# A graph layer on one core: three of eighty gathers per loop body as one-row transfers from two queues

## The chip, the cores and the metric

The kernel runs on one core of a Trainium2 chip. A core has five engines with queues of their own: TensorE (PE; its weight loads are shown as PEld), VectorE (DVE), ScalarE (ACT), GpSimd (POOL) and SyncE (SP, which here only waits and issues transfers). Transfers are carried out by 16 DMA engines, which all queues share. Engines wait for one another by semaphores. The metric is the device time of one execution in microseconds (us), from the first to the last instruction with what lies around it.

## The reference

There are 12,500 nodes with 64 features each (`x`) and 212,500 edges with a source, a destination and 64 features each; the edges come sorted by destination. For every edge the normalized features of its source are put beside the edge's own, multiplied by a 128x128 matrix and clipped at zero. These messages are averaged over the edges with the same destination, and a second layer gives the node's update:

```python
h = jnp.maximum(_layernorm(x, axis=-1), 0.0)          # y below
msg_in = jnp.concatenate([y[src], edge_x], axis=1)
msg = jax.nn.relu(msg_in @ W_pre + b_pre)
z_sum = jax.ops.segment_sum(msg, dst, num_segments=num)
deg = jax.ops.segment_sum(jnp.ones(dst.shape, msg.dtype), dst, num_segments=num)
z = z_sum / jnp.maximum(deg, 1.0)[:, None]
h = jax.nn.relu(z @ W_up + b_up) + y
x = x + jnp.where(deg[:, None] > 0, h, y)
```

All values are float32, the indices int32.

## The kernel before

**Head.** All nodes are normalized in SBUF and written to a table `h_table` in HBM (12,500 rows of 256 bytes). In the meantime the destinations are turned into places within a window of 64 nodes, one window per chunk.

**Chunks and steps.** A chunk is 512 edges, four tiles (`J = 4`) of 128. There are 415 chunks and a tail of 20 edges; five chunks (`U = 5`) make a step, so there are 83 steps. The first three steps stand in the head (their gathers for the first ten chunks read `x` itself, which is normalized in place). The other 80 steps run in loops of two steps, ten chunks, per pass: 40 passes on POOL and ACT, 38 on SP with two written out, and two loops of about half each on PE and DVE. Forty gathers make a pass, eighty four steps.

**A chunk's way.** Its 128x4x128 block `comb` has the sources' features in one half of each row and the edge's own in the other. A ring of ten such blocks (`RING = 10`) lets the loads run ahead.
- SP loads the edge half, one transfer per chunk (line 220), as soon as the chunk ten before it has been turned (the semaphore `turned`).
- POOL gathers the source half with four indirect transfers (`gather`, line 364), each with 128 indices out of `src_idx`, also behind `turned`.
- PE turns the four tiles (`turn`, line 514; it waits for all four gathers by `h_in` and the edge half by `edge_in`), ACT copies the result out of PSUM (`chunk`, line 448), PE multiplies by the matrix one chunk later (line 520), DVE clips (line 749), PE sums into the window by a one-hot matrix two chunks later (line 530), and DVE adds the window to the sums in SBUF (lines 762, 764; before them it loads the window's place into a register, line 753).
- Once per step ACT stages 150 finished nodes (`stage`, line 453), PE projects them, and DVE finishes them; SP loads their `x` and `h` (lines 277, 278) and stores the result (line 286).

**What sets the order.** Each engine's code is written out by hand, and each engine takes its own in order. At the start of a step SP waits until the last gather that reads the index buffer has landed (`load_next_idx`, line 265) and only then loads the indices for the next use of that buffer (line 216), after which it issues the step's five edge loads and the finishing step's transfers. POOL's loop closes at line 378; its only waits are for indices and for `turned`.

Of the kernel before, what the change touches and what calls it, by code (L numbers as in the profile page):

```python
# [5 lines left out]
def gnn_kernel(nc, x, src, dst, edge, W_pre, b_pre, W_up, b_up, out):  # L6
# [27 lines left out]
    BODIES = (STEPS - LAG) // 2  # L34
    assert LAG + 2 * BODIES == STEPS
    MIDDLE = BODIES // 2
    PAIRS = RAW // 2

# [15 lines left out]
    assert LOOP_FIN * FIN + EXTRA * 2 * NP == N and G_FIN * 2 * NP == N and LOOP_FIN == 2 * BODIES  # L54
# [21 lines left out]
    edge_chunks = edge[0:TAIL0, :].rearrange("(c p j) f -> c p j f", p=P, j=J)  # L76
    x_main = x[0:MAIN, :].rearrange("(p k) f -> p k f", k=NK)

    h_table = nc.dram_tensor("h_table", [N, D], f32)
    h_main = h_table[0:MAIN, :].rearrange("(p k) f -> p k f", k=NK)  # L80

    with ExitStack() as ctx:
# [43 lines left out]
        src_idx = [sb(f"src_idx{k}", [P, U, J], i32) for k in range(2)]  # L126
        onehot = [sb(f"onehot{k}", [P, J, WIN]) for k in range(U)]
# [54 lines left out]
        h_in = [sem(f"h_in{k}") for k in range(RING)]  # L182
        idx_loads_begun, gathers_begun = sem("idx_loads_begun"), sem("gathers_begun")
# [24 lines left out]
        def after_loop(e):  # L208
            return LOOP_FIN * FIN + e * 2 * NP

# [3 lines left out]
        def _(sp):  # L214
# [79 lines left out]
            for i in range(2):  # L294
                load_next_idx(LAG + 2 * i, 1, i + 1)
                for u in range(U):
                    load_next_edges(FIRST + RING * i + u, U + u)
                if i == 0:
                    load_more()
                else:  # L300
                    load_part(2 * i - 1, 1)
                load_next_idx(LAG + 2 * i + 1, 0, i + 2)
                for u in range(U):
                    load_next_edges(FIRST + RING * i + U + u, u)
                if i == 0:
                    load_part(0, 0)
                else:
                    store_result(0, 0)
                    load_next_part(2, 0)
            with sp.Fori(2, BODIES) as i:  # L310
                load_next_idx(2 * i + LAG, 1, i + 1)
                for u in range(U):
# [4 lines left out]
                for u in range(U):  # L317
# [12 lines left out]
            sp.wait_ge(stored[0], 16 * BODIES)  # L330
            sp.wait_ge(stored[1], 16 * BODIES)
# [18 lines left out]
        def _(pool):  # L350
# [27 lines left out]
            with pool.Fori(0, BODIES) as i:  # L378
                pool.wait_ge(idx_in[1], 16 * i + 32)
                for u in range(U):  # L380
                    pool.wait_ge(turned, RING * i + (FIRST + u - (RING - 1)))  # L381
                    gather(U + u, h_table, src_idx[1][:, u, :])
                pool.wait_ge(idx_in[0], 16 * i + 48)
                for u in range(U):
                    pool.wait_ge(turned, RING * i + (FIRST + U + u - (RING - 1)))  # L385
                    gather(u, h_table, src_idx[0][:, u, :])
# [23 lines left out]
        def _(act):  # L410
# [54 lines left out]
            with act.Fori(0, BODIES) as i:  # L465
                for u in range(RING):
                    chunk(RING * i + (FIRST + u), FIRST + u)
# [27 lines left out]
        def _(pe):  # L495
# [14 lines left out]
            def turn(n, k, uses):  # L510
                pe.wait_ge(edge_in[k], 16 * uses)
                pe.wait_ge(h_in[k], 16 * J * uses)
# [45 lines left out]
            def body(i):  # L558
                for u in range(RING):
                    n, k = RING * i + (FIRST + u), FIRST + u  # L560

                    turn(n, k % RING, i + (2 if u < U else 3))
                    multiply(n - 1, k - 1)
                    sum_window(n - 2, k - 2)
                    if u % U == 3:
                        pe.wait_ge(staged, 2 * i + (u // U + 1))
                        project(HALF)

            with pe.Fori(0, MIDDLE) as i:
                body(i)  # L570
# [48 lines left out]
        def _(dve):  # L619
# [114 lines left out]
            normalize(3)  # L734
            dve.wait_ge(rel_cols_done, 4)
# [73 lines left out]
            def body(i, first=False):  # L809
                for u in range(RING):  # L810
# [115 lines left out]
```

## Time and profile before

| | |
|---|---|
| median of three runs | 2117.6 us (2115.56 to 2118.87) |
| the profiled execution's own time | 2117.23 us |
| its span in the trace | 2115.1 us |
| busy share | POOL 75%, PE 68%, PEld 65%, DVE 46%, ACT 15% |
| chain that ended last | POOL 70%, issue 24% |
| gathers in the trace (line 364) | 1620 from the table, 40 from `x` |
| DMA, mean | 60 GB/s |

The profile is one execution, seen by the hardware profiler. The chain is followed back from the last instruction: at each step to what released it, or to the instruction before it on its engine; "issue" is time in which an engine waited for nothing that the profile shows. An engine name with a q behind it (SPq, ACTq) is the engine's sequencer, which waits, branches, computes on registers and issues transfers; that is not counted as busy. The time of a transfer's issue is the time that it holds the queue; it lands later.

### The profile page before, as it was taken

What the parts mean: (1) busy time and instruction counts of PE and PEld (TensorE: products, weight loads), DVE (VectorE), ACT (ScalarE), POOL (GpSimd) and SP (SyncE); (2) the same over time, 40 slices, a digit from 0 to 9 for tenths busy, and PEclk for the clock granted to TensorE, in tenths of its full rate; (3) what the DMA queues carried; (4) which work ended last, traced back from release to release, by engine and by line L of the source; (5) the groups of instructions that cost most, each with busy time, mean ns of one, the idle gap of its engine ahead of it and who ended that gap; (6) DMA issues with size and microseconds to landing.
All of it is one profiled execution on the core that took longest, in us unless ns stands there. A gap on an engine that the chain in (4) does not pass through costs nothing.

```text
span 2115.1 us, 33006 instructions
## 1 busy us (share of the span) xinstructions
PE 1433.5 (68%) x8994; PEld 1381.3 (65%) x8994; DVE 970.1 (46%) x2750; ACT 324.2 (15%) x587; POOL 1587.6 (75%) x1669
## 2 busy tenths in 40 slices
PE   1876666666767666776766767776666767676766
PEld 0866666666666666766656666676666667576666
DVE  6744444444444444444454444444444444444444
ACT  6411111111111111111111111111111111111111
POOL 7777777777777777777777777777777777777775
PEclk9877878787787777778677787777787787878777
DMA  6322333222222233322232223322222223332231
GB/s 174 86 56 56 60 63 59 56 56 55 56 56 56 56 58 63 60 56 56 56 56 56 56 56 60 64 58 55 56 56 56 56 56 57 62 61 56 56 58 22
DMA packets 370160, 127.05 MB, mean 60 GB/s; under 512 B 342210, under 2 KB 342476, under 8 KB 370060
## 3 DMA queue, kind: packets, MB, share of 16 engines
q1 hardware_dynamic: 316990, 72.34, 16.0%
q0 software_dynamic: 53152, 54.51, 14.6%
q8 instruction: 7, 0.11, 0.0%
q14 instruction: 11, 0.08, 0.0%
HBM read 120.30 MB, written 6.40 MB: 60 GB/s over the span
## 4 chain that ended last, share of the span: by engine, by line
POOL 70%; issue 24%; DVE 2%; POOLq 1%; PE 1%; ACT 1%; DMA 0%; DVEq 0%; SPq 0%; ACTq 0%
POOL comb L364 70%; ACT nodes L425 1%; DVE stats L637 1%; PE bank L520 1%; POOLq L362 0%; POOLq L385 0%; PE bank L530 0%; DMA nodes<-in_x_dram 0%; POOLq L378 0%; POOLq L381 0%; PE bank L514 0%; DMA comb<-h_table,src_idx 0%; DVE nodes L647 0%; DVE e_stats L637 0%; DVE acc L699 0%
## 5 line engine op out<-in xcount | busy, mean ns | idle before, releaser
L364 POOL DMA_INDIRECT comb<-h_table,src_idx x1620 | 1545.8, 954 | 495.4 <-issue 491.8
L514 PE MATMUL bank<-ident,comb 128*128 128x128 f32 x1660 | 340.9, 341 | 625.5 <-DMA comb<-h_table,src_idx 615.3
L749 DVE TENSOR_TENSOR msg<-bank,b_neg 128x512 f32<-128x512 f32 x415 | 286.9, 691 | 1000.2 <-PE bank L520 999.3
L514 PEld LDWEIGHTS bank<-ident,comb 128*128 128x128 f32 x1660 | 224.7, 172 | 674.2 <-issue 476.5
L520 PE MATMUL bank<-w_pre,comb_t 128*128 128x128 f32 x3320 | 635.3, 356 | 26.8 <-ACT comb_t L448 26.5
L520 PEld LDWEIGHTS bank<-w_pre,comb_t 128*128 128x128 f32 x3320 | 592.7, 267 | 28.7 <-issue 24.3
L530 PEld LDWEIGHTS bank<-onehot,msg 128*128 128x128 f32 x3320 | 563.3, 255 | 1.5 <-DVE msg L749 1.4
L530 PE MATMUL bank<-onehot,msg 128*128 128x64 f32 x3320 | 557.3, 327 | 1.0 <-DVE msg L749 1.0
L448 ACT ACTIVATE comb_t<-bank 128x512 f32<-128x512 f32 x415 | 247.6, 597 | 1743.4 <-PE bank L514 1743.3
L759 DVE TENSOR_REDUCE deg_win<-onehot 128x64 f32<-128x256 f32 x415 | 244.5, 589 | 58.2 <-issue 17.1
L742 DVE TENSOR_TENSOR onehot<-iota,rel_cols 128x256 f32<-128x256 f32 x415 | 176.4, 425 | 9.0 <-issue 8.9
L762 DVE TENSOR_TENSOR acc<-acc,bank 128x64 f32 x415 | 89.2, 215 | 35.7 <-PE bank L530 34.4
L764 DVE TENSOR_TENSOR acc<-acc,deg_win 128x64 f32 x415 | 94.2, 227 | 4.9 <-issue 0.3
L537 PE MATMUL bank<-w_up,sums 128*75 128x65 f32 x324 | 51.9, 252 | 2.7 <-ACT sums L453 2.7
L538 PE MATMUL bank<-b_last,sums 128*75 128x65 f32 x324 | 50.6, 247 | 0.0
L364 POOL DMA_INDIRECT comb<-in_x_dram,src_idx x40 | 39.9, 999 | 13.8 <-issue 11.9
L537 PEld LDWEIGHTS bank<-w_up,sums 128*75 128x75 f32 x324 | 40.7, 170 | 2.8 <-issue 2.8
L538 PEld LDWEIGHTS bank<-b_last,sums 128*75 128x75 f32 x324 | 39.4, 165 | 0.0
L453 ACT ACTIVATE sums<-acc 128x300 f32 (+1 forms) x81 | 36.4, 450 | 5.2 <-DVE acc L860 5.1
L774 DVE SCALAR_TENSOR_TENSOR upd<-bank,deg_inv 75x128 f32<-75x128 f32 (+1 forms) x82 | 23.5, 287 | 2.8
L778 DVE TENSOR_TENSOR res<-upd,xh 75x128 f32<-75x128 f32 x80 | 23.0, 287 | 2.8
L425 ACT ACTIVATE nodes<-nodes,shift,rstd 128x64 f32<-128x64 f32 x68 | 23.0, 426 | 3.3 <-DVE shift L667 3.3
(96 smaller groups left out, 151.3 us busy)
## 6 DMA issues: line engine op xcount, KB each, us to landing
comb<-in_edge_attr_dram SPq DMA_DIRECT2D x415, 128.0 KB, 2.8
comb<-h_table,src_idx POOLq DMA_INDIRECT x1620, 2.5
x_part<-in_x_dram SPq DMA_DIRECT2D x80, 37.5 KB
h_part<-h_table SPq DMA_DIRECT2D x80, 37.5 KB
out_dram<-res SPq DMA_DIRECT2D x80, 37.5 KB
nodes<-in_x_dram SPq DMA_DIRECT2D x3, 768.0 KB, 10.6
h_table<-nodes SPq DMA_DIRECT2D x3, 768.0 KB
src_idx<-in_src_dram SPq DMA_DIRECT2D x83, 10.0 KB
```

What stands on the lines that cost most here:

```text
L364: pool.indirect_dma_start(out=comb[k][:, j, 0:D], out_offset=None, in_=table[:, :], in_offset=bass.IndirectOffsetOnAxis(ap=index[:, j:j + ...
L448: act.activation(comb_t[k % 2][:, :, :], ps_t[k % 2][:, :].rearrange("p (j e) -> p j e", j=J), ACT.Copy).then_inc(evacuated, 1)
L514: last = pe.transpose(ps_t[k % 2][:, j * P:(j + 1) * P], comb[k][:, j, :], ident[:, :])
L520: last = pe.matmul(ps_m[k % 2][:, j * F:(j + 1) * F], comb_t[k % 2][:, j, :], w_pre[:, :], start=True, stop=True)
L530: last = pe.matmul(ps_w[k % 2][:, 0:WIN], msg[k % 2][:, j, :], onehot[k % U][:, j, :], start=(j == 0), stop=(j == J - 1))
L537: pe.matmul(o, sums[:, 0, q, 0:p], w_up[:, :], start=True, stop=False)
L538: last = pe.matmul(o, sums[:, 1, q, 0:p], b_last[:, :], start=False, stop=True)
L742: dve.tensor_tensor(onehot[k % U][:, :, :], iota[:, 0:WIN].unsqueeze(1).broadcast_to([P, J, WIN]), rel.unsqueeze(2).broadcast_to([P, J, WI ...
L749: dve.tensor_tensor(msg[k % 2][:, :, :], ps_m[k % 2][:, :].rearrange("p (j f) -> p j f", j=J), b_neg[:, :].unsqueeze(1).broadcast_to([P, J ...
L759: dve.tensor_reduce(deg_win[:, :], onehot[k % U][:, :, :].rearrange("p j w -> p w j"), AX.X, ALU.add).then_inc(deg_summed, 1)
L762: dve.tensor_tensor(z, z, ps_w[k % 2][:, 0:WIN], ALU.add).then_inc(added, 1)
L764: dve.tensor_tensor(deg, deg, deg_win[:, :], ALU.add).then_inc(deg_added, 1)
```

## The change

The loops now take four steps (20 chunks, `SC`) per pass, 20 bodies in all; body 0 is written out ahead of the loop on every engine, the last one too on ACT. In each body but the first, three chunks (places 3, 10 and 17 of the body, `ROW_U`) have only three of their four tiles gathered by POOL. The fourth tile of such a chunk, 128 rows, comes by 128 transfers of one row of 256 bytes each: 56 (partitions 0 to 55) are issued by SP and 72 by ACT. Each has its source address in a register.

The addresses are made in the head: SP loads the three chunks' sources of all bodies (`row_src`), DVE multiplies those of the fourth tile by 256 (`row_off`), and SP stores them to a table in HBM (`row_table`). In the loop SP loads one row of the table (128 offsets) per such tile into `row_at`, and both queues read 8 or 12 of them at a time into registers (`fetch_rows`, line 246 of the new code for the load, line 250 for the transfers).

The issues are spread over the body: SP issues a part after every chunk's edge load, beginning with the chunk itself; ACT issues a part after every chunk's copy, beginning with the copy of the chunk ten before (whose block is then free). Before such a chunk PE waits for the gathers and for both sets of rows.

```diff
-    BODIES = (STEPS - LAG) // 2
-    assert LAG + 2 * BODIES == STEPS
+    SB = 4
+    SC = SB * U
+    BODIES = (STEPS - LAG) // SB
+    assert LAG + SB * BODIES == STEPS and SC % RING == 0 and LAG % 2 == 1 and SB % 2 == 0
     MIDDLE = BODIES // 2
     PAIRS = RAW // 2
+    ROW_U = (3, 10, 17)
+    ROW_TILES = len(ROW_U)
+    ROW_J = J - 1
+    ROW_SP = 56
+    ROW_BY_SP, ROW_BY_ACT = 16 * ROW_SP, 16 * (P - ROW_SP)
...
+    def row_parts(first, past):
+        parts = {}
+        for r, (u, to) in enumerate(zip(ROW_U, ROW_U[1:] + (ROW_U[0] + SC,))):
+            cuts = [first + 4 * (q * ((past - first) // 4) // (to - u)) for q in range(to - u + 1)]
+            for q in range(to - u):
+                parts[(u + q) % SC] = (r, cuts[q], cuts[q + 1])
+        return parts
+    SP_PARTS, ACT_PARTS = row_parts(0, ROW_SP), row_parts(ROW_SP, P)
...
+    row_chunks = src[FIRST * CHUNK:TAIL0].rearrange("(i c e) -> i c e", i=BODIES, c=SC)[:, ROW_U[0]::ROW_U[1] - ROW_U[0], :]
...
+    row_table = nc.dram_tensor("row_table", [BODIES, ROW_TILES * P], i32)
+    h_bytes = h_table[:, :].rearrange("n f -> (n f)").bitcast(mybir.dt.uint8)
...
+        row_src = sb("row_src", [BODIES, ROW_TILES, CHUNK], i32)
+        row_off = sb("row_off", [BODIES, ROW_TILES, P], i32)
+        row_at = [sb(f"row_at{r}", [1, P], i32) for r in range(ROW_TILES)]
...
+        def fetch_rows(eng, kind, r, first, past, landed):
+            slot = (U + ROW_U[r]) % RING
+            offsets = nc.values_load_multi_w_load_instructions(
+                row_at[r][0:1, first:past], engines=[kind], min_val=0, max_val=(N - 1) * D * 4,
+                skip_runtime_bounds_check_because="the sources are nodes")[1]
+            for p, offset in zip(range(first, past), offsets):
+                eng.dma_start(comb[slot][p:p + 1, ROW_J, 0:D].bitcast(mybir.dt.uint8),
+                              h_bytes[bass.ds(offset, D * 4)].rearrange("(a b) -> a b", a=1)).then_inc(landed, 16)
...
+            sp.dma_start(row_src[:, :, :], row_chunks).then_inc(row_src_in, 16)
...
+            sp.wait_ge(row_off_made, 1)
+            sp.dma_start(row_table[:, :], row_off[:, :, :].rearrange("i r p -> i (r p)")).then_inc(row_table_stored, 16)
...
+            def load_rows_at(i, r):
+                if not isinstance(i, int) or i > 1:
+                    sp.wait_ge(rows_by_sp[r], ROW_BY_SP * (i - 1))
+                    sp.sem_inc(sp_rows_begun, 1)
+                    sp.wait_ge(rows_by_act[r], ROW_BY_ACT * (i - 1))
+                    sp.sem_inc(sp_rows_begun, 1)
+                sp.dma_start(row_at[r][:, :], row_table[bass.ds(i, 1), r * P:(r + 1) * P]).then_inc(row_at_in[r], 16)
+            def rows_part(i, u):
+                r, first, past = SP_PARTS[u]
+                of = i if u >= ROW_U[0] else i - 1
+                if not isinstance(of, int) or of > 0:
+                    if first == 0:
+                        sp.wait_ge(row_at_in[r], 16 * of)
+                        sp.sem_inc(sp_rows_begun, 1)
+                    fetch_rows(sp, mybir.EngineType.SP, r, first, past, rows_by_sp[r])
+            def load_body(i):
+                for t in range(SB):
+                    k = (LAG + t) % 2
+                    load_next_idx(SB * i + (LAG + t), k, SB // 2 * i + (LAG + t) // 2)
+                    for u in range(t * U, (t + 1) * U):
+                        if not isinstance(i, int) or i > 0:
+                            for r in range(ROW_TILES):
+                                if u == max(ROW_U[r] - 4, 0):
+                                    load_rows_at(i, r)
+                        load_next_edges(SC * i + (FIRST + u), (U + u) % RING)
+                        rows_part(i, u)
+                    if isinstance(i, int) and i == 0 and t < LAG:
+                        if t == 0:
+                            load_more()
+                        else:
+                            load_part(t - 1, k)
+                    else:
+                        store_result(SB * i + (t - LAG), k)
+                        load_next_part(SB * i + (t - 1), k)
+            load_body(0)
+            sp.wait_ge(row_table_stored, 16)
+            load_body(1)
             with sp.Fori(2, BODIES) as i:
-                load_next_idx(2 * i + LAG, 1, i + 1)
-                for u in range(U):
-                    load_next_edges(RING * i + (FIRST + u), U + u)
-                store_result(2 * i - 3, 1)
-                load_next_part(2 * i - 1, 1)
-                load_next_idx(2 * i + (LAG + 1), 0, i + 2)
-                for u in range(U):
-                    load_next_edges(RING * i + (FIRST + U + u), u)
-                store_result(2 * i - 2, 0)
-                load_next_part(2 * i, 0)
+                load_body(i)
+            for u in range(ROW_U[0]):
+                rows_part(BODIES, u)
...
-            def gather(k, table, index):
+            def gather(k, table, index, tiles=J):
                 pool.sem_inc(gathers_begun, 1)
-                for j in range(J):
+                for j in range(tiles):
...
+            def gather_body(i, with_rows):
+                for t in range(SB):
+                    k = (LAG + t) % 2
+                    pool.wait_ge(idx_in[k], 16 * (SB // 2) * i + 16 * ((LAG + t) // 2 + 1))
+                    for u in range(t * U, (t + 1) * U):
+                        pool.wait_ge(turned, SC * i + (FIRST + u - (RING - 1)))
+                        gather((U + u) % RING, h_table, src_idx[k][:, u % U, :], ROW_J if with_rows and u in ROW_U else J)
+            gather_body(0, False)
+            with pool.Fori(1, BODIES) as i:
+                gather_body(i, True)
...
+            def rows_part(i, u):
+                r, first, past = ACT_PARTS[(u + RING) % SC]
+                of = i + (u + RING - ROW_U[0]) // SC
+                if not isinstance(of, int) or 0 < of < BODIES:
+                    if first == ROW_SP:
+                        act.wait_ge(row_at_in[r], 16 * of)
+                        act.sem_inc(act_rows_begun, 1)
+                    fetch_rows(act, mybir.EngineType.Activation, r, first, past, rows_by_act[r])
+            def body(i):
+                for u in range(SC):
+                    chunk(SC * i + (FIRST + u), FIRST + u)
                     if u % U == 2:
 
-                        act.wait_ge(added, RING * i + (FIRST + u - 2))
-                        act.wait_ge(deg_added, RING * i + (FIRST + u - 2))
-                        stage((2 * i + u // U) * FIN, HALF)
+                        act.wait_ge(added, SC * i + (FIRST + u - 2))
+                        act.wait_ge(deg_added, SC * i + (FIRST + u - 2))
+                        stage((SB * i + u // U) * FIN, HALF)
+                    rows_part(i, u)
...
+            act.wait_ge(h_stored, 16 * (len(PIECES) + 1))
+            body(0)
+            with act.Fori(1, BODIES - 1) as i:
+                body(i)
+            body(BODIES - 1)
...
+                pe.wait_ge(h_in[k], 16 * J * uses if tiles is None else 16 * tiles)
...
+                    uses = SC // RING * i + (k // RING + 1)
+                    rows = [r for r in range(ROW_TILES) if (ROW_U[r] - u) % RING == 0]
+                    if rows and (not isinstance(i, int) or i > 0):
+                        r = rows[0]
+                        tiles = (SC // RING * J - 1) * i + (J * (k // RING + 1) + (0 if u >= ROW_U[r] else 1))
+                        if u == ROW_U[r]:
+                            pe.wait_ge(rows_by_sp[r], ROW_BY_SP * i)
+                            pe.wait_ge(rows_by_act[r], ROW_BY_ACT * i)
+                        turn(n, k % RING, uses, tiles)
+                    else:
+                        turn(n, k % RING, uses)
...
+            dve.wait_ge(row_src_in, 16)
+            dve.tensor_scalar(row_off[:, :, :], row_src[:, :, ROW_J::J], float(D * 4), None, ALU.mult
+                              ).then_inc(row_off_made, 1)
```

PE's, DVE's, ACT's and SP's loop bodies are else the old ones with indices for four steps; the counts that PE waits for at those ring places allow for one gather less per body.

On **POOL**, in the loop's body: `comb8` is the ring's block of the chunk at place 3, filled by four gathers before

```order
L364 DMA comb7<-h_table,src_idx1 128x64 [waits turned]
L364 DMA comb7<-h_table,src_idx1 128x64 x3
L381 REGISTER_ALU
L364 DMA comb8<-h_table,src_idx1 128x64 [waits turned]
L364 DMA comb8<-h_table,src_idx1 128x64 x3
L381 REGISTER_ALU
```

(the chunks for `comb7` and `comb8`) and now by three:

```order
L428 DMA comb7<-h_table,src_idx1 128x64 [waits turned]
L428 DMA comb7<-h_table,src_idx1 128x64 x3
L447 REGISTER_ALU
L428 DMA comb8<-h_table,src_idx1 128x64 [waits turned]
L428 DMA comb8<-h_table,src_idx1 128x64 x2
L447 REGISTER_ALU
L428 DMA comb9<-h_table,src_idx1 128x64 [waits turned]
L428 DMA comb9<-h_table,src_idx1 128x64 x3
L445 REGISTER_ALU
```

One gather fewer fills the ring's block 8; its neighbours are as before.

On **SP**, in the loop, from the edge load into `comb8` on. Before, the edge loads of a step follow one another, and the result and the finishing step's loads come behind them:

```order
L220 DMA comb8<-in_edge_attr_64_dram 128x4x64
L269 REGISTER_ALU
L220 ISA [waits turned]
L220 DMA comb9<-in_edge_attr_64_dram 128x4x64
L285 REGISTER_ALU
L286 ISA [waits res_ready]
L286 DMA out_0_dram<-res1 75x2x64
L277 ISA [waits xh_made]
```

Now, at the same place of the loop, a register load and eight one-row transfers stand behind each edge load (`row_at0` holds the offsets of the tile that goes into `comb8`):

```order
L262 DMA comb8<-in_edge_attr_64_dram 128x4x64
L354 REGISTER_ALU
L246 TENSOR_LOAD row_at0 [waits row_at_in0]
L250 DMA comb8<-h_table 1x256 x8
L312 REGISTER_ALU
L262 ISA [waits turned]
L262 DMA comb9<-in_edge_attr_64_dram 128x4x64
L246 TENSOR_LOAD row_at0
L250 DMA comb8<-h_table 1x256 x8
L330 REGISTER_ALU
```

Each edge load, and all that follows in the queue, has moved behind the rows ahead of it.

On **ACT**, in the loop, copies of chunks followed one another before:

```order
L448 ACTIVATE comb_t1<-bank1 128x512 [waits multiplied,turned]
L445 REGISTER_ALU
L448 ACTIVATE comb_t0<-bank0 128x512 [waits multiplied,turned]
L453 ISA [waits deg_added,added]
L453 ACTIVATE sums<-acc 128x4x75
```

Now a part of the rows stands between two copies; here the part after the copy of the chunk at place 13 of the body, the first one of the next body's first tile, which waits for its offsets (`row_at_in0`):

```order
L538 ISA
L246 TENSOR_LOAD row_at0 [waits row_at_in0]
L250 DMA comb8<-h_table 1x256 x8
L511 REGISTER_ALU
L514 ACTIVATE comb_t1<-bank1 128x512 [waits multiplied,turned]
L246 TENSOR_LOAD row_at0
L250 DMA comb8<-h_table 1x256 x12
L511 REGISTER_ALU
L514 ACTIVATE comb_t0<-bank0 128x512 [waits multiplied,turned]
```

The copy of the next chunk has moved behind a register load and eight or twelve transfers.

## Rows read from the trace of the kernel before

**Rows 1.** Page, chain that ended last: share of the span by engine, by line

```profile
POOL 70%; issue 24%; DVE 2%; POOLq 1%; PE 1%; ACT 1%; DMA 0%; DVEq 0%; SPq 0%; ACTq 0%
POOL comb L364 70%; ACT nodes L425 1%; DVE stats L637 1%; PE bank L520 1%; POOLq L362 0%; POOLq L385 0%; PE bank L530 0%; DMA nodes<-in_x_dram 0%; POOLq L378 0%; POOLq L381 0%; PE bank L514 0%; DMA comb<-h_table,src_idx 0%; DVE nodes L647 0%; DVE e_stats L637 0%; DVE acc L699 0%
```

**Rows 2.** Page, part 1: busy us, share of the span, instructions of each engine

```profile
PE 1433.5 (68%) x8994; PEld 1381.3 (65%) x8994; DVE 970.1 (46%) x2750; ACT 324.2 (15%) x587; POOL 1587.6 (75%) x1669
```

**Rows 3.** Waits: engine, line <- releaser: us in total, times, longest us

```profile
PE bank L514 <- DMA comb<-h_table,src_idx: 615.3, 379, 3.5
POOL comb L364 <- issue: 503.7, 1653, 0.3
...
POOL comb L364 <- PE bank L514: 1.5, 5, 0.3
```

**Rows 4.** Line 364, the gathers: duration ns min/median/max, first and last start; landing

```profile
L364 POOL DMA_INDIRECT comb<-h_table,src_idx x1620: 940/945/1232, 57.6 to 2095.8; - x180
...
DMA to landing us min/median/max: 2.3/2.5/4.0
```

**Rows 5.** Timeline of POOL: start us, us, instruction, [idle before <-releaser]

```profile
1001.22 0.94 POOL L364 DMA_INDIRECT comb<-h_table,src_idx  x1 [0.30 <-issue]
1002.47 0.94 POOL L364 DMA_INDIRECT comb<-h_table,src_idx  x1 [0.30 <-issue]
```

**Rows 6.** Line 378, branch of POOL's two-step loop: duration ns, first and last start

```profile
L378 POOLq COMPARE_BRANCH  x40: 40/45/50, 118.0 to 2081.6; - x40
```

**Rows 7.** Waits of SP's queue: us in total, times, longest us

```profile
SPq L265 <- DMA comb<-h_table,src_idx: 1456.4, 79, 19.8
```

**Rows 8.** Timeline of SP's queue, one step of five chunks: its first and last issue

```profile
1016.63 0.39 SPq L216 DMA_DIRECT2D src_idx<-in_src_dram  x1
...
1022.39 0.38 SPq L278 DMA_DIRECT2D h_part<-h_table  x1
```

**Rows 9.** Timeline of SP's queue, the head: one number, and 20-row transfers

```profile
15.13 0.29 SPq L242 DMA_DIRECT2D base_row<-in_dst_dram  x1
15.47 6.49 SPq L220 DMA_DIRECT2D comb<-in_edge_attr_dram  x8
...
23.61 0.37 SPq L249 DMA_DIRECT2D tail_src<-in_src_dram  x1
24.02 0.33 SPq L250 DMA_DIRECT2D tail_dst<-in_dst_dram  x1
```

**Rows 10.** SP's issues by line: duration ns min/median/max, first and last start

```profile
L216 SPq DMA_DIRECT2D src_idx<-in_src_dram x83: 389/400/696, 0.7 to 2047.8; - x83
...
L220 SPq DMA_DIRECT2D comb<-in_edge_attr_dram x415: 539/543/1722, 5.7 to 2051.7; - x139
...
L277 SPq DMA_DIRECT2D x_part<-in_x_dram x80: 335/336/627, 91.8 to 2054.1; - x80
...
L278 SPq DMA_DIRECT2D h_part<-h_table x80: 330/375/550, 92.5 to 2054.5; - x80
...
L286 SPq DMA_DIRECT2D out_dram<-res x80: 330/438/620, 138.3 to 2103.0; - x80
```

**Rows 11.** Register loads of one value, by line: duration ns min/median/max

```profile
L753 DVEq TENSOR_LOAD <-base_ok x415: 300/305/554, 58.4 to 2104.5; - x139
...
L394 POOLq TENSOR_LOAD <-n_outside x1: 504/504/504, 2082.8 to 2082.8; - x1
...
L329 SPq TENSOR_LOAD <-n_outside x1: 585/585/585, 2113.0 to 2113.0; - x1
```

**Rows 12.** ACT's copy of a chunk, line 448, and its queue's part, line 447

```profile
L448 ACT ACTIVATE comb_t<-bank x415: 577/597/637, 51.9 to 2099.1; 128x512 f32<-128x512 f32 x139
...
L447 ACTq EVENT_SEMAPHORE  x333: 17/17/17, 57.3 to 2096.0; - x167
```

**Rows 13.** Windows: us; busy of PE, PEld, DVE, ACT, POOL; clock, DMA share, GB/s

```profile
1000.00:1100.00 100.00, 67.19 (x412) 64.79 (x412) 45.74 (x124) 12.72 (x23) 75.93 (x80) 0.75 0.30 58
```

More of the change, by code:

```diff
@@ L33, in gnn_kernel @@
     FIRST = LAG * U
-    BODIES = (STEPS - LAG) // 2
-    assert LAG + 2 * BODIES == STEPS
+    SB = 4
+    SC = SB * U
+    BODIES = (STEPS - LAG) // SB
+    assert LAG + SB * BODIES == STEPS and SC % RING == 0 and LAG % 2 == 1 and SB % 2 == 0
     MIDDLE = BODIES // 2
     PAIRS = RAW // 2
+    ROW_U = (3, 10, 17)
[11 more added lines that the diff above has]
+    SP_PARTS, ACT_PARTS = row_parts(0, ROW_SP), row_parts(ROW_SP, P)
+    assert len(SP_PARTS) == SC and all((U + u) % RING not in (U - 1, RING - 1) for u in ROW_U)
     NK = N // P
@@ L53, in gnn_kernel @@
     G_FIN = N // (2 * NP)
-    assert LOOP_FIN * FIN + EXTRA * 2 * NP == N and G_FIN * 2 * NP == N and LOOP_FIN == 2 * BODIES
+    assert LOOP_FIN * FIN + EXTRA * 2 * NP == N and G_FIN * 2 * NP == N and LOOP_FIN == SB * BODIES
     C = D + 1
@@ L182, in gnn_kernel @@
         h_in = [sem(f"h_in{k}") for k in range(RING)]
+        row_src_in, row_off_made, row_table_stored = sem("row_src_in"), sem("row_off_made"), sem("row_table_stored")
+        row_at_in = [sem(f"row_at_in{r}") for r in range(ROW_TILES)]
+        rows_by_sp, rows_by_act = ([sem(f"rows_by_{name}{r}") for r in range(ROW_TILES)] for name in ("sp", "act"))
+        sp_rows_begun, act_rows_begun = sem("sp_rows_begun"), sem("act_rows_begun")
         idx_loads_begun, gathers_begun = sem("idx_loads_begun"), sem("gathers_begun")
@@ L377, in _ @@
                 gather(n % RING, h_table, src_idx[0][:, n % U, :])
[L378 to L386, printed above, removed]
+            def gather_body(i, with_rows):
[8 more added lines that the diff above has]
+                gather_body(i, True)
             pool.wait_ge(tail_in, 16 * 4)
@@ L508, in _, with turn @@
                 last.then_inc(rel_turned, 1)
[L510 removed]
+            def turn(n, k, uses, tiles=None):
                 pe.wait_ge(edge_in[k], 16 * uses)
[L512 removed]
+                pe.wait_ge(h_in[k], 16 * J * uses if tiles is None else 16 * tiles)
                 for j in range(J):
@@ L558, in body @@
             def body(i):
-                for u in range(RING):
-                    n, k = RING * i + (FIRST + u), FIRST + u
-                    turn(n, k % RING, i + (2 if u < U else 3))
+                for u in range(SC):
+                    n, k = SC * i + (FIRST + u), FIRST + u
+                    uses = SC // RING * i + (k // RING + 1)
[9 more added lines that the diff above has]
+                        turn(n, k % RING, uses)
                     multiply(n - 1, k - 1)
@@ L565, in body @@
                     if u % U == 3:
-                        pe.wait_ge(staged, 2 * i + (u // U + 1))
+                        pe.wait_ge(staged, SB * i + (u // U + 1))
                         project(HALF)
-            with pe.Fori(0, MIDDLE) as i:
+            body(0)
+            with pe.Fori(1, MIDDLE) as i:
                 body(i)
@@ L807, in _, with body @@
             dve.wait_ge(acc_zero, 2 + len(ZEROINGS))
-            def body(i, first=False):
-                for u in range(RING):
-                    n, k = RING * i + (FIRST + u), FIRST + u
+            def body(i):
+                for u in range(SC):
+                    n, k = SC * i + (FIRST + u), FIRST + u
                     one_hot(n, k)
@@ L815, in body @@
                     if u % U == 4:
-                        finish(2 * i + u // U, u // U, 1 if first else i + 1)
-            with dve.Fori(0, 1) as i:
-                body(i, True)
+                        t = u // U
+                        finish(SB * i + t, t % 2, SB // 2 * i + (t // 2 + 1))
+            body(0)
             with dve.Fori(1, MIDDLE) as i:
```

25 lines of the change are left out of this document (3 added, 22 removed).

## The prediction

> **What bounds the kernel now.** I read the page's chain first. POOL holds 70% of it, all of it in the gathers of line 364, and most of the 24% called issue is the gap between one gather and the next [rows 1]. The other engines have room: PE is busy 68% of the span, DVE 46%, ACT 15% [rows 2]. The table of waits says who is late. PE stood still for 615.3 us for gathers that had not landed. POOL in turn waited for PE's turned chunks only 5 times, 1.5 us in all; its 503.7 us of "issue" are 1653 gaps of at most 0.3 us behind its own gathers [rows 3]. So nothing but POOL's own queue sets the pace of the loop, and PE may fall several chunks behind (a ring of ten) before POOL feels it.
>
> The price of a gather comes from its line and from the loop's branch. One takes 0.945 us at the median and starts 1.25 us after the one before [rows 4, 5]. The branch of the two-step loop ran 40 times, first at 118.0 and last at 2081.6 us, so a pass of 40 gathers takes 1963.6 / 39 = 50.35 us: 1.259 us for each gather, slow ones included, and **100.7 us for the eighty of four steps** [rows 6].
>
> **Part 1: what leaves POOL.** The new loop has 20 bodies of four steps; body 0 keeps eighty gathers, the other 19 have 77. That is 57 gathers, and 57 x 1.259 = **71.7 us** if POOL stays the bound; a body then takes 96.9 us.
>
> **Part 2: what SP takes over.** SP slept 1456.4 us at line 265, where it waits for a step's last gather before it loads the next indices [rows 7]. What it does in a step runs from 1016.63 to 1022.77, 6.1 us [rows 8]; with some 0.15 us of register work ahead of it that is 25.2 us in four steps. Per body it now also issues 168 one-row transfers, 20 register loads (8 or 12 offsets each) and 3 loads of an offset row.
>
> *A row.* No row of before is a 256-byte transfer to one partition. The nearest is the single number of line 242: 0.293 us, the next issue 0.34 us after it [rows 9]. Above it stand the 20-row transfers of the head, up to 0.41 us from start to start [rows 9], and the 150 rows of line 277, 0.335 us in most cases [rows 10]. Below it I see no end but nought, since the head's transfers are slower than the loop's (line 277: 0.627 us at most, 0.335 at least). I take 0.34 us: 168 x 0.34 = 57.1 us. Ends: 0.25 and 0.41.
>
> *A register load.* DVE's load of one value takes 0.305 us at the median, in the loop; POOL's and SP's single ones at the end took 0.504 and 0.585 us [rows 11]. How it grows with 8 or 12 values no row shows. From below: as for one value, 0.3 us. From above: each value as long as a whole load. I take 0.5 us a load, SP's and POOL's rows being the nearest in engine: 10 us. The trace has one value per load and cannot decide between these. The Trainium skill, "Runtime: NRT & Kernel Launch", section "Instruction fetch mechanics", speaks against this change: it gives about 200 ns for each register even in bulk. That would be 33.6 us on SP where I put 10; it is a rival below.
>
> *Offset rows:* 3 x (0.34 + about 0.3 of waits and registers) = 1.9 us. Each waits for rows of a body earlier, landed long ago. **SP's sum: 25.2 + 57.1 + 10 + 1.9 = 94.2 us**, 2.7 under POOL's 96.9. The cover is thin. With the loads at 0.5, SP is hidden to 0.356 us a row, and breaks even with the old body at (100.7 - 37.1) / 168 = 0.379 us. Behind SP's row issues queue its edge loads, results, and the next step's indices, for which POOL waits; these may come up to a step late before that tells, so one stall costs nothing, only a sum over 96.9 does.
>
> **Part 3: what ACT takes over.** 216 rows x 0.34 = 73.4 us and 20 loads, 10 us. ACT's own 24 instructions run in the engine while its queue goes on (597 ns each, the queue's part of a wait is 17 ns [rows 12]); I put 0.15 us of queue time on each chunk and 0.5 us on each stage, 5 us. **Sum 88.4 us**, hidden too, even to 0.397 us a row. What stands behind these rows is the copy of the next chunk, for which PE's multiply waits: 8 or 12 rows and a load are 3.2 to 4.6 us, under the 4.84 us of a chunk. One wait is new and comes late: ACT wants the first offsets after its copy of chunk 13 of a body, while SP asks for that offset row only when the gather of chunk 14 has landed, and a load lands 2.5 us or so later. So ACT and PE will fall some 7 us behind the landings once (from the copy to the next landing about 3.6 us, an index issue 0.7, the load 2.5) and stay there. POOL does not wait for it, the ring holding nine further chunks of 4.84 us, and the last seven chunks issue no rows, so the lag is given back before the end. Price 0; without the ring it would be 7 us.
>
> **Part 4: the rest.** In the head: one load of sources, one small multiply on DVE (behind the last normalize, so not ahead of the table's store), one store. I allow 1.5 us. Traffic: 384 rows of 256 B in 97 us are 1 GB/s beside 58, DMA engines 30% busy [rows 13]. I allow 2 us for slower gathers. PE, DVE: the same work; their waits at the three row chunks are for rows issued at least two chunks ahead.
>
> **Sum.** The profiled execution took 2117.23 us (span 2115.1 and 2.1 around it), 0.4 from the runs' median of 2117.6. 2117.2 - 71.7 + 1.5 + 2 = **2049 us**.
>
> **Rivals.**
> 1. *The queues almost fill.* At 0.365 us a row SP needs 98.4 us, and gains 19 x 2.3 = 43 us: 2117 - 43 + 3 = 2077 us; anywhere from 2065 to 2113. For it: the margin of 2.7 us, and every ingredient is rounded from rows of the head. Against: the head's prices are high.
> 2. *Slower: SP's queue becomes the bound* as soon as 168 rows and 20 loads take over 73.6 us. At 0.41 us a row SP needs 106.0 us, 5.3 more than the old body: 2117 + 19 x 5.3 + 3 = 2221 us. With each register at a whole load's 0.305 us (168 x 0.305 + 20 x 0.05 = 52.2 in place of 10) SP needs 136.4 us: +678, 2798 us. For it: the head's 0.41 and a load whose growth nobody has seen. Against: SP's and POOL's 0.5 us are already dear for one value, DVE's is 0.3. By the page's 200 ns in the place of 0.305, the loads take 34.6 us and the time is 2464 us; the trace, with one value at 0.305, excludes neither.
> 3. *The two queues share what makes descriptors.* If an issue held a common generator for its whole 0.293 us, 384 rows (112.5 us) and SP's present issues (20 x 0.543, 4 x 0.40, 4 x 1.15 = 17.1 us [rows 10]) would take 130 us: +29 x 19, near 2670 us. Before, SP alone issues in this way, so nothing speaks for or against. The Trainium skill, "Perfetto Trace Analysis", section "DMA Instruction — HWDGE (DVE, Sync)", tells of one block that makes descriptors for more than one sequencer and is locked by one at a time; by it this rival's 2670 us is the dearest case.
> 4. *It does nothing:* the three gathers leave POOL for certain, so "same" is only SP landing by chance on 100.7 us (0.379 a row).
>
> **Chances.** Forecast (2042 to 2065) 0.48; rival 1 0.19; no change 0.05; rival 2 by the row's price (2122 to 2235) 0.15; rival 2 by the loads, or rival 3, 0.13. So faster 0.67, same 0.05, slower 0.28; "same" is within 0.2%, 4.2 us, about what three runs spread over 3.3 us can tell. The range 2040 to 2235 leaves out the dear cases above (0.13) and little below. The forecast's own range is 2042 to 2065.
>
> **What would show it.** POOL still 1.25 us from gather to gather, its loop's branch every 96.9 us, still in about 70% of the chain: part 1 right. SP's one-row issues 0.34 us from start to start, its wait for a step's last gather down from some 74 us per body (4 x 1456.4 / 79) to a few, but there: part 2. If that wait is gone and POOL waits for indices, SP is the bound. ACT's rows slower than SP's, or both slower while both issue: rival 3. The register load at 0.5 us, or growing with 8 and 12: it decides rival 2. PE waiting for rows instead of gathers, and POOL for turned chunks, would say that the lag of part 3 is not held by the ring. The forecast is wrong if a body is over 98 us, whatever the cause.

## The result: slower by 4.9%, and the profile after

The changed kernel takes 2221.4 us (median of 4 runs, 2219.9 to 2222.4); the kernel before, run beside it, 2118.2 us (2115.6 to 2118.9). The ratio is 1.0489, with an interval of 1.0471 to 1.0507. The prediction said 2049 us, faster, with 0.28 for slower.

The chain that ended last, from the page after; it answers to [rows 1]:

```profile
SPq 63%; issue 19%; PE 6%; POOL 5%; ACTq 2%; DVE 2%; DMA 1%; ACT 1%; DVEq 0%; POOLq 0%
SPq L250 32%; SPq L246 15%; SPq L262 9%; POOL comb L428 5%; PE bank L605 2%; PE bank L615 2%; ACTq L250 2%; PE bank L599 2%; SPq L258 1%; SPq L322 1%; SPq L331 1%; SPq L323 1%; DMA comb<-h_table 1%; ACT nodes L491 1%; SPq L346 1%
```

POOL went from 70% to 5%, and SP's queue from nothing to 63%. L250 is a one-row transfer, L246 a register load of offsets, L262 an edge load. The busy engines, beside [rows 2], do not show it, since issuing does not count as busy:

```profile
PE 1416.5 (64%) x8994; PEld 1348.4 (61%) x8994; DVE 966.4 (44%) x2751; ACT 323.9 (15%) x587; POOL 1531.7 (69%) x1612
```

The waits of POOL's gathers and of PE's turns (us in total, times, longest), beside [rows 3], turned round:

```profile
POOL comb L428 <- issue: 474.5, 1533, 1.6
...
PE bank L599 <- DMA comb<-h_table: 340.5, 57, 10.3
POOL comb L428 <- DMA src_idx<-in_src_dram: 149.6, 47, 5.6
...
POOL comb L428 <- PE bank L599: 28.6, 23, 5.3
```

POOL now waits 149.6 us for indices that SP issues late, and PE waits for rows (DMA comb<-h_table, three landings per body) where it waited for gathers. SP, which slept 1456.4 us in 79 waits [rows 7], has seven such waits left; the second row of its table is the edge loads' wait for a free buffer:

```profile
SPq L308 <- DMA comb<-h_table,src_idx: 74.1, 7, 20.0
SPq L262 <- PE bank L599: 23.6, 16, 5.1
```

The gathers and the loop branches of POOL, SP and ACT (duration ns min/median/max, first and last start); the first two answer to [rows 4, 6]:

```profile
L428 POOL DMA_INDIRECT comb<-h_table,src_idx x1563: 938/945/1392, 57.4 to 2183.3; - x196
```

```profile
L451 POOLq COMPARE_BRANCH  x19: 40/53/54, 264.8 to 2169.4; - x19
```

```profile
L381 SPq COMPARE_BRANCH  x18: 48/54/54, 363.3 to 2183.1; - x18
```

```profile
L554 ACTq COMPARE_BRANCH  x18: 44/50/50, 294.8 to 2113.6; - x18
```

The same stretch as in [rows 13] (us; busy of PE, PEld, DVE, ACT, POOL with counts; clock, DMA share, GB/s) holds 73 gathers instead of 80:

```profile
1000.00:1100.00 100.00, 64.02 (x384) 60.52 (x384) 39.67 (x110) 12.73 (x23) 68.02 (x73) 0.68 0.27 55
```

There are 57 gathers fewer, each as long as before. SP's body lasts (2183.1 - 363.3) / 17 = **107.0 us**. POOL's first two passes between branches took 97.7 and 97.3 us, near the 96.9 that part 1 gave; the third took 105.7 and the others 105.0 to 107.3. SP had slack at the start, spent it, and then set the pace for all. In a stretch of POOL's timeline in which its indices are there, the gathers start 1.25 us apart as in [rows 5]:

```profile
1002.90 0.94 POOL L428 DMA_INDIRECT comb<-h_table,src_idx  x1 [0.30 <-issue]
1004.15 0.94 POOL L428 DMA_INDIRECT comb<-h_table,src_idx  x1 [0.30 <-issue]
1005.39 0.94 POOL L428 DMA_INDIRECT comb<-h_table,src_idx  x1 [0.30 <-issue]
```

The span grew by 103.0 us (2115.1 to 2218.1), and POOL's branches say where. Before, the branch at the same place was the fourth, by 118.0 + 3 x 50.35 at 269.1 us; now it stands at 264.8, 4.3 earlier (body 1 has three gathers fewer). From there to the last branch it took 1904.6 us in place of 18 x 100.7 = 1812.6: +92.0. Behind the last branch the kernel before needed 2115.1 - 2081.6 = 33.5 us, now 48.7, since SP is 14 us behind POOL by then and still issues rows: +15.2. Sum +102.9.

**What fills SP's body.** Each instruction on SP's queue is charged from its start to the next one's start, over ten bodies:

```
                                   predicted   measured, us per body
168 one-row transfers                57.1        56.85   (46.12 transfer + 10.73 register move)
20 register loads                    10.0        20.3    (1.016 each)
behind the loop's branch              0           2.6
SP's own issues, offset rows         27.1        27.3
sum                                  94.2       107.0
```

The transfers and loads by line; the two loads answer to [rows 11], and ACT's are beside SP's:

```profile
L246 ACTq TENSOR_LOAD <-row_at x380: 716/957/1162, 161.4 to 2180.5; - x190
L246 SPq TENSOR_LOAD <-row_at x380: 686/972/1205, 163.0 to 2190.0; - x190
```

```profile
L250 ACTq DMA_DIRECT2D comb<-h_table x4104: 213/214/717, 162.3 to 2185.1; - x196
L250 SPq MOVE comb<-h_table x3192: 29/29/42, 164.0 to 2195.1; - x200
L250 SPq DMA_DIRECT2D comb<-h_table x3192: 224/225/402, 164.0 to 2195.1; - x200
```

SP's own kinds of issue, for [rows 10], moved little (the edge load 543 to 554 ns, the index load 400 to 408):

```profile
L258 SPq DMA_DIRECT2D src_idx<-in_src_dram x83: 389/408/699, 0.8 to 2157.4; - x83
```

```profile
L262 SPq DMA_DIRECT2D comb<-in_edge_attr_dram x415: 539/554/1727, 5.7 to 2175.8; - x139
```

The three items can be seen in one stretch of SP's timeline, from the end of one body into the next (compare [rows 8]; x4 is four issues in a row):

```profile
1003.57 0.54 SPq L250 DMA_DIRECT2D comb<-h_table  x2
1004.21 0.37 SPq L331 DMA_DIRECT2D out_dram<-res  x1
1004.79 0.36 SPq L322 DMA_DIRECT2D x_part<-in_x_dram  x1
1005.24 0.38 SPq L323 DMA_DIRECT2D h_part<-h_table  x1
1008.65 0.42 SPq L258 DMA_DIRECT2D src_idx<-in_src_dram  x1
1009.57 0.26 SPq L346 DMA_DIRECT2D row_at<-row_table  x1
1010.13 0.61 SPq L262 DMA_DIRECT2D comb<-in_edge_attr_dram  x1
1011.87 1.31 SPq L250 DMA_DIRECT2D comb<-h_table  x4
```

Four rows take 1.31 us. Nothing is issued from 1005.62 to 1008.65, nor from 1010.74 to 1011.87. The chain of waits, piece by piece, says what stands in those two holes (start, us, what):

```profile
1005.75 0.05 SPq L381
1005.80 2.50 issue
1008.30 0.07 SPq L381
...
1010.79 0.97 SPq L246
1011.79 0.04 SPq L250
```

The first is 2.50 us between the loop's branch and the next instruction, with no wait for any semaphore. The second is the load of eight offsets.

### The profile page after: what moved, and what is told of

Same layout as the page of the kernel before. It is cut to its first block, busy times and chain, and to the rows that moved or that the text cites. A ratio compares the mean times of both kernels' runs of the same rounds, so it can differ in the third digit from the quotient of the medians.

```text
span 2218.1 us, 48097 instructions
## 1 busy us (share of the span) xinstructions
PE 1416.5 (64%) x8994; PEld 1348.4 (61%) x8994; DVE 966.4 (44%) x2751; ACT 323.9 (15%) x587; POOL 1531.7 (69%) x1612
## 4 chain that ended last, share of the span: by engine, by line
SPq 63%; issue 19%; PE 6%; POOL 5%; ACTq 2%; DVE 2%; DMA 1%; ACT 1%; DVEq 0%; POOLq 0%
SPq L250 32%; SPq L246 15%; SPq L262 9%; POOL comb L428 5%; PE bank L605 2%; PE bank L615 2%; ACTq L250 2%; PE bank L599 2%; SPq L258 1%; SPq L322 1%; SPq L331 1%; SPq L323 1%; DMA comb<-h_table 1%; ACT nodes L491 1%; SPq L346 1%
## 5 line engine op out<-in xcount | busy, mean ns | idle before, releaser
L428 POOL DMA_INDIRECT comb<-h_table,src_idx x1563 | 1489.6, 953 | 638.9 <-issue 462.7
L605 PEld LDWEIGHTS bank<-w_pre,comb_t 128*128 128x128 f32 x3320 | 567.2, 257 | 442.7 <-ACT comb_t L514 417.1
L615 PEld LDWEIGHTS bank<-onehot,msg 128*128 128x128 f32 x3320 | 554.3, 252 | 1.5 <-DVE msg L848 1.5
L599 PEld LDWEIGHTS bank<-ident,comb 128*128 128x128 f32 x1660 | 254.1, 190 | 395.7 <-issue 382.8
L622 PE MATMUL bank<-w_up,sums 128*75 128x65 f32 x324 | 61.2, 285 | 2.7 <-ACT sums L519 2.7
L623 PE MATMUL bank<-b_last,sums 128*75 128x65 f32 x324 | 60.2, 282 | 0.0
L622 PEld LDWEIGHTS bank<-w_up,sums 128*75 128x75 f32 x324 | 48.7, 202 | 2.8 <-issue 2.8
L623 PEld LDWEIGHTS bank<-b_last,sums 128*75 128x75 f32 x324 | 48.1, 199 | 0.0
L519 ACT ACTIVATE sums<-acc 128x300 f32 (+2 forms) x81 | 36.4, 450 | 5.1 <-DVE acc L959 5.1
L881 DVE TENSOR_TENSOR xh<-x_part,h_part 75x128 f32<-75x128 f32 x80 | 22.6, 282 | 5.5 <-DMA h_part<-h_table 5.3
```

The lines of the kernel that those rows point to most:

```text
L428: pool.indirect_dma_start(out=comb[k][:, j, 0:D], out_offset=None, in_=table[:, :], in_offset=bass.IndirectOffsetOnAxis(ap=index[:, j:j + ...
L599: last = pe.transpose(ps_t[k % 2][:, j * P:(j + 1) * P], comb[k][:, j, :], ident[:, :])
L605: last = pe.matmul(ps_m[k % 2][:, j * F:(j + 1) * F], comb_t[k % 2][:, j, :], w_pre[:, :], start=True, stop=True)
L615: last = pe.matmul(ps_w[k % 2][:, 0:WIN], msg[k % 2][:, j, :], onehot[k % U][:, j, :], start=(j == 0), stop=(j == J - 1))
L622: pe.matmul(o, sums[:, 0, q, 0:p], w_up[:, :], start=True, stop=False)
```

## The experiments

The theory, formed from the trace after: SP's queue is the bound, not for the rows, which cost what was forecast, but for the loads (about 1 us each) and the gap behind the branch. The rivals: the two queues hold one another up; the four-step loop itself costs; the rows' landings or PE's new waits cost. All runs stand beside the kernel before on the same chip.

**Loads out of the loop (e1).** Every row is still issued.

```diff
+            if kind not in held:
+                held[kind] = nc.values_load_multi_w_load_instructions(row_at[r][0:1, first:first + 12], ...)[1]
+            offsets = held[kind]
```

> The twelve offsets that each queue needs are loaded once ahead of its loop and used again for every part, so the loop keeps every row transfer and every register move and loses its 20 register loads on each queue (rows then come from the wrong sources; nothing else is left out). Theory, SP's queue is the bound: SP's 107.0 us per body lose 20 x 1.016 = 20.3, ACT's 99.4 busy us lose 16.2, both fall under POOL's 96.9, so POOL sets the pace again: 2117 - 72 + 3 = about 2048 us (2043 to 2060). Rival A, the rows' and copies' delay (ACT's copies behind the rows, PE behind the copies) sets the pace: the rows stay, so 2180 to 2221. Rival B, POOL itself is slowed by the longer loop's code loads or by the row traffic: 2180 to 2221, with POOL's gathers over 1.3 us apart.

Measured 2044.1 us (2042.7 to 2047.2), ratio 0.9649, interval 0.9633 to 0.9665. All 384 rows a body, issued by both queues, and 74 us faster than before. (The rows come from the same twelve sources on each queue, over and over; c1 below has the right ones.) POOL's branch and its wait for indices:

```profile
L455 POOLq COMPARE_BRANCH  x19: 40/53/54, 266.1 to 2011.6; - x19
```

```profile
POOL comb L432 <- DMA src_idx<-in_src_dram: 3.6, 2, 2.0
```

(2011.6 - 266.1) / 18 = 97.0 us a body, and SP waits for gathers again:

```profile
SPq L312 <- DMA comb<-h_table,src_idx: 224.6, 65, 20.3
```

The loads therefore decide the sign. They do so as a sum: 107.0 - 20.3 = 86.7 us leaves SP under POOL's 97, the branch's gap included (e1's 168 rows took 59.6 us on SP, 2.7 more than in the changed kernel, and it still slept).

**No rows at all (e4).** POOL's 77 gathers remain; rows, loads and offset rows go, and PE's waits for them.

```diff
-                                    load_rows_at(i, r)
+                                    pass
...
-                        rows_part(i, u)
...
-                            pe.wait_ge(rows_by_sp[r], ROW_BY_SP * i)
-                            pe.wait_ge(rows_by_act[r], ROW_BY_ACT * i)
+                            pass
```

> No row transfer, no register load and no offset row at all, on either queue; POOL's 77 gathers in each of 19 bodies stay, the fourth tiles of 57 chunks are left unfilled. It is the gain without its price. Theory: POOL-bound at 77 x 1.259 = 96.9 us per body: 2117 - 72 + 2 = 2047 us (2043 to 2052). Rival B, the four-step loops cost something by themselves: 2055 to 2120.

Measured 2043.8 us (2040.6 to 2046.7), ratio 0.9655, interval 0.9638 to 0.9671: the same as e1. Where the queues have room, 384 rows a body cost nothing: not by traffic, not by PE's waits, not by the lag of part 3. Against 2118.3 us this is the worth of 57 gathers, 74.5 us, where part 1 said 71.7.

**Half of SP's rows (e2), half of ACT's (e3).** The loads stay, every second transfer goes.

```diff
-    ROW_BY_SP, ROW_BY_ACT = 16 * ROW_SP, 16 * (P - ROW_SP)
+    ROW_BY_SP, ROW_BY_ACT = 16 * ROW_SP // 2, 16 * (P - ROW_SP)
...
-            for p, offset in zip(range(first, past), offsets):
+            for p, offset in list(zip(range(first, past), offsets))[::2 if first < ROW_SP else 1]:
```

(e3 has `>=` for `<`, and halves ROW_BY_ACT.)

> SP issues every second one of its rows (28 of 56 per tile; the others are left out, ACT's 72 are kept, all register loads are kept). Theory: SP falls to 107.0 - 84 x 0.338 = 78.6 us per body and ACT is next with about 99.4 us of queue time: 2117 - 19 x 1.3 = about 2093 us (2060 to 2115), ACT now without waits for PE and POOL waiting for turned chunks. Rival A, delay in the chain of ACT and PE: stays near 2221, since ACT's part is unchanged. Rival C, the two queues share a descriptor generator: ACT's rows get cheaper than 0.34 us apart.

> ACT issues every second one of its rows (36 of 72 per tile; the others are left out, SP's 56 are kept, all register loads are kept). Theory: SP's queue still needs 107.0 us per body, so nothing changes: 2215 to 2222 us. Rival A, ACT's copies behind its rows set the pace: 108 x 0.34 = 37 us per body less in front of the copies, so POOL-bound, about 2050 us. Rival C, a shared generator: SP's rows come closer than 0.338 us and the time falls to 2100 to 2190.

e2: 2075.4 us, one run. e3: 2217.7 us, one run, near the 2219.9 of the changed kernel's profiled run: half of ACT's rows may go and nothing changes. SP's branch and its rows in e3:

```profile
L381 SPq COMPARE_BRANCH  x18: 48/54/54, 364.1 to 2179.0; - x18
```

```profile
L250 SPq DMA_DIRECT2D comb<-h_table x3192: 224/225/308, 165.2 to 2191.0; - x200
```

(2179.0 - 364.1) / 17 = 106.8 us a body, and a row 225 ns as before: SP's issues do not speed up when ACT has half as many. In the changed kernel itself SP's row issues take 232.7 ns on the mean while ACT issues too, and 229.8 ns while it does not. In c1 the two numbers are 238.3 and 230.5. The queues hardly slow one another, and rival 3 falls.

In e2 the chain goes to the other queue, and its branch gives that queue's body:

```profile
ACTq 57%; issue 19%; ACT 9%; POOL 7%; PE 5%; DVE 2%; DMA 0%; DVEq 0%; POOLq 0%; SPq 0%
```

```profile
L554 ACTq COMPARE_BRANCH  x18: 44/50/50, 293.8 to 1980.9; - x18
```

(1980.9 - 293.8) / 17 = 99.2 us: 73.7 for 216 rows, 18.4 for 20 loads, 2.6 behind the branch and 4.5 of its own, charged on ACT's queue as on SP's above. POOL's passes stayed near 97 for the first thirteen, took 98.7 to 99.4 in the next four and 95.6 in the last. Two rows of e2's waits show how ACT's lag of some 2 us a body reached POOL:

```profile
SPq L262 <- PE bank L599: 231.4, 116, 6.4
```

```profile
POOL comb L428 <- DMA src_idx<-in_src_dram: 9.8, 12, 2.3
```

SP's edge loads waited for blocks of the ring that PE had not yet turned, so SP's indices came late. POOL waited for those, and not for turned chunks as expected: of these waits none is over 0.3 us. So ACT, too, was over POOL's 96.9, where part 3 had it at 88.4.

**The four-step loop alone (e5).** All eighty gathers, no rows; e4's edits, and:

```diff
-                        gather((U + u) % RING, h_table, src_idx[k][:, u % U, :], ROW_J if with_rows and u in ROW_U else J)
+                        gather((U + u) % RING, h_table, src_idx[k][:, u % U, :], J)
```

> The four-step loops alone: all eighty gathers on POOL, no rows, no register loads, no offset rows in the loop (the table in the head is still made). Theory: the same as before, 2117 to 2121 us, POOL-bound. Rival B, the longer loops cost by themselves: 2125 or more.

Measured 2118.2 us (10 runs), ratio 0.9985, interval 0.9976 to 0.9995. The new loop form costs nothing.

**Longer loads (e7).** One load serves two neighbouring parts, 8 to 24 offsets; 12 loads a body on SP and 11 on ACT, the same rows.

```diff
+    PER_LOAD = 2
...
+            if place == 0 or kind not in held or held[kind][3] != r or held[kind][1] <= first:
...
+                held[kind] = (first, loaded_past, nc.values_load_multi_w_load_instructions(
+                    row_at[r][0:1, first:loaded_past], ...)[1], r)
+            begun, _, values, _ = held[kind]
+            offsets = values[first - begun:past - begun]
```

> All of the change, but one register load serves two parts (8 to 24 offsets at a time; 12 loads on SP and 11 on ACT per body in place of 20). Theory, a load on SP costs 0.51 us and 0.057 for each register: 12 x 0.54 + 168 x 0.057 = 16.1 us in place of 20.3, SP 102.8 us per body, 2221 - 18 x 4.2 = 2145 us (2130 to 2160), and a load of 16 takes 1.42 us, one of 24 1.88. Rival, each register costs the same and nothing for the load: no change, 2221, a load of 16 takes 1.95 us. Rival, each load costs the same: SP 98.9 us, 2075 us.

Measured 2164.9 us, one run, outside the range expected. SP's branch and the loads:

```profile
L396 SPq COMPARE_BRANCH  x18: 48/54/54, 359.9 to 2125.7; - x18
```

```profile
L259 SPq TENSOR_LOAD <-row_at x228: 965/1342/1513, 163.3 to 2132.2; - x114
```

The loads take 16.2 us a body (12 x 1.35), 4.1 less than 20.3; but the body went only from 107.0 to (2125.7 - 359.9) / 17 = 103.9. By line, 0.4 us of the missing 0.9 stands in register arithmetic of the edge loads' wait (0.92 us for 0.52) and 0.3 behind a wait for ACT's rows (0.54 for 0.21). But these are two of the stops described under "What is behind the branch", which in the changed kernel fall into rows. With the stops set aside, e7's 168 rows took 56.5 us for 55.5; why they cost more stays open. The time follows the body: 18 bodies, each 3.2 us shorter, make 58 us of 2219.9, or 2162.

**One gather in forty (c1).** The same mechanism, with less on the queues: two-step bodies, one gather of forty replaced, its rows in seven parts on each queue.

```diff
-    SB = 4
+    SB = 2
...
-    ROW_U = (3, 10, 17)
+    ROW_U = (3,)
...
-        for r, (u, to) in enumerate(zip(ROW_U, ROW_U[1:] + (ROW_U[0] + SC,))):
+        for r, (u, to) in enumerate(zip(ROW_U, [u + 7 for u in ROW_U])):
...
+                if u not in SP_PARTS:
+                    return
```

> Loop body of two steps again, one gather of forty replaced (place 3, 56 rows by SP, 72 by ACT, each in seven parts); 39 bodies with 39 gathers. Theory: per 40-gather body SP needs 12.7 + 0.7 + 56 x 0.338 + 7 x 1.0 = 39.3 us, ACT 72 x 0.338 + 7 x 0.85 + 3 = 33 us, POOL 39 x 1.259 = 49.1, so POOL is the bound everywhere: 2117 - 39 x 1.259 + 3 = 2071 us (2065 to 2078), faster than both kernels; the SP and ACT loops are short, so the 2.6 us at the branch are gone. If the price of the rows were anywhere but in a full queue (a cost per row that nothing hides): 26 rows of every 40 that the changed kernel had, thus 2117 + 0.68 x 103 = 2187.

Measured **2071.2 us** (2070.8 to 2073.1, 5 runs), ratio 0.9769, interval 0.9755 to 0.9782: faster than both kernels. POOL's branch, POOL's wait for indices and SP's wait for a step's gathers:

```profile
L453 POOLq COMPARE_BRANCH  x39: 40/50/53, 166.8 to 2037.8; - x39
```

```profile
POOL comb L430 <- DMA src_idx<-in_src_dram: 2.8, 2, 2.0
```

```profile
SPq L308 <- DMA comb<-h_table,src_idx: 383.3, 41, 15.9
```

(2037.8 - 166.8) / 38 = 49.24 us a pass, against 50.35 before [rows 6]; 39 gathers by 1.259 are 49.1. SP sleeps 383 us: the queue has room, and the gather removed is paid in full.

**What is behind the branch.** The page's list of DMA queues counts instruction transfers (packets, MB, share). After:

```profile
q14 instruction: 236, 1.93, 0.3%
```

e4, whose loops have no rows, has

```profile
q14 instruction: 18, 0.15, 0.0%
```

and e3

```profile
q14 instruction: 130, 1.06, 0.2%
```

SP's pass of the changed kernel has 498 instructions in the queue, ACT's 531: both show the gap of about 2.6 us. e3 has cut ACT's pass to 315, and ACT's gap is 0.2 us; e2 has cut SP's to 330, and SP's gap is still 2.6. The packets agree: (236 - 18) / 18 passes / 2 long loops are 6.1 a pass of a loop, and with one long loop left, (130 - 18) / 18 = 6.2. (e2's page has 216, which leaves 4.9 for SP's shorter pass.) So a long pass has instructions loaded again each time. The same passes show a second mark of it: a stop of about 0.3 us at every 128th instruction, at the same places in each body (on SP's queue of the changed kernel behind the 27th, 155th, 283rd and 411th after the branch, 1.3 us a body, which the table above counts as rows). SP's pass of 196 instructions in c1 and ACT's of 315 in e3 have neither the gap nor these stops. That the gap is this loading is argued from the coincidence, and no run took the loading away from SP alone. The Trainium skill, "Runtime: NRT & Kernel Launch", section "Instruction fetch mechanics", says that a taken branch whose target lies outside a window of two pages, of 256 instructions each, has to fetch the target's page first. The counts agree in kind: whether 315 or 330 instructions fit two pages hangs on where the loop begins in its page, which the trace does not show. What such a branch costs the page does not say; about 2.6 us here.

## Why the prediction was wrong, step by step

- **Part 1, POOL's 71.7 us: right.** 74.5 us in e4 and 49.24 us a pass in c1, with POOL the bound in both.
- **Part 2, the row at 0.34 us: right.** 56.85 / 168 = 0.338, of which the transfer's instruction is 0.225 at the median and a register move that sets its address 0.029, the rest gaps between them and the stops named above. The nearest rows of the head gave it well.
- **Part 2, the register load at 0.5 us: this is the step that failed.** It measured 1.016 us, start to start. By the medians of loads of 8, 12 and 16 offsets it is about 0.51 us and 0.057 for each register on SP; by those of 8, 12, 20 and 24 about 0.25 and 0.059 on ACT. The one-value load of 0.585 [rows 11] was the fixed part with one register, and the prediction took it, rounded down, for the whole. That is 10.3 of the 12.8 us by which the body exceeds its forecast. The upper bound, 0.305 a register, was five times too much; the rival worked out from it put 52.2 us on loads that took 20.3.
- **Part 2, a branch at nothing: also wrong.** 2.6 us a body, not listed as a cost at all. In e1 it is hidden, so it does not decide alone: 94.2 + 2.6 = 96.8 would just have fitted, 94.2 + 10.3 = 104.5 would not.
- **Part 3, ACT at 88.4 us: wrong in the same two terms**, 99.2 in e2: 18.4 us for the loads put at 10, and 2.6 behind the branch. A part of 12 rows with its load took 12 x 0.341 + 1.0 = 5.1 us, over the 4.84 of a chunk that it was to stay under. Repairing SP alone would not have brought the forecast. Its 0.397 us a row is also a slip: (100.7 - 15) / 216 is where ACT meets the old body; hidden under 96.9 it would be only to 0.379.
- **Part 3, the lag of ACT and PE at nothing: right.** PE waits for row landings (235.6 us in e1), and e1 still equals e4; POOL's waits for turned chunks are 0.3 us at most there.
- **Part 4, head and traffic 3.5 us: no more than that**; e1 and e4 came out 5 us under the 2049.
- **Rival 2 was the mechanism, but by another price.** Its 2221 us used 0.41 a row and half a microsecond a load; the truth is 0.338 and 1.016, and the agreement of the total is chance. **Rival 3** is refuted by e3, **rival 4** by the ratio. **Rival 1** was the right worry: the margin of 2.7 us was too thin.
- **The rule weighed in the prediction was right to object and wrong in size.** The Trainium skill, "Runtime: NRT & Kernel Launch", section "Instruction fetch mechanics", gives about 200 ns for each register; the loads here, out of SBUF, measured 57, so its 2464 us was too dear. Where the two differ the measurement decides.

The list of what would show it did its work: the wait for a step's last gather all but gone and POOL waiting for indices is the sign that SP is the bound, and the body of 107 is over 98.

## What to carry to other kernels

A queue that issues many small transfers by register has to be summed with everything between the transfers: the load of the addresses, the move that sets each one, and the loop's branch; a margin of 3% vanishes in the first term that no row priced. Before trading an engine's work for a queue's, choose the share so that the slower queue keeps sleep in each pass: one gather in forty gains 2.3%, three in eighty lose 4.9%. If the trace has the operation only with one operand, its growth with more is the unknown to bound closely, or to avoid.

## What the runs showed that was not expected

- A load of several registers costs a fixed part and 57 to 59 ns for each: 8 values 0.970 us and 12 values 1.197 at the median on SP, 0.723 and 0.959 on ACT.
- On SP and ACT a pass of 330 queue instructions or more paid about 2.6 us behind its branch each time; one of 315 or fewer, 0.2 to 0.3. PE's passes of 941 instructions in the same kernel show no such gap.
- Two queues issuing 384 small transfers in a body hardly slowed one another: SP's issues took 1% longer while ACT issued (232.7 for 229.8 ns), ACT's were not longer while SP did (244.7 for 253.3).
- A queue that is 2 us a body too slow may go unseen for thirteen bodies while the blocks of a ring absorb it (e2): the first passes of a loop do not show its bound.
